# Two fused transformer layers on eight cores: helpers in halves and quarters, and instruction sequences written out in another order

## The chip, the cores and the metric

The kernel runs on the 8 cores of one Trainium2 chip. The 64 sequences of the batch are divided, eight to a core; the cores exchange nothing. Each core has TensorE (PE, matrix products into PSUM), VectorE (DVE), ScalarE (ACT), GpSimd (POOL) and SyncE (SP, which issues every DMA here). The engines run their own instruction lists in order and meet through semaphores.

The metric is the device time of the slowest core. Before the change it is 348.77 us, the median of three runs (348.49 to 350.15).

## The reference

Two layers follow each other on a state x of 128 positions by 128 channels per sequence, with a context of 77 positions.

```python
# layer 0: cross-attention with rotary positions, 16 query heads, 4 key heads of 64; gated MLP
h, kv = rmsnorm(x, ln1_w), rmsnorm(ctx, ln1_w)
q, k, v = rope(h @ Wq), rope(kv @ Wk), kv @ Wv          # 16, 4 and 4 heads
probs = softmax(q @ k.T / 8 + mask)                     # 16 x 128 x 77 per sequence
hidden = x + (probs @ v) @ Wo
y = rmsnorm(hidden, ln2_w)
x = hidden + (silu(y @ Wgate) * (y @ Wup)) @ Wdown

# layer 1: relative attention (XLNet), 16 heads of 64; MLP with relu
q, k, v, r = x @ Wq, ctx @ Wk, ctx @ Wv, position_encoding @ Wr
ac = (q + content_bias) @ k.T
bd = rel_shift((q + position_bias) @ r.T)               # each query row shifted by its position
ef = where(segment, (q + segment_bias) @ seg1, (q + segment_bias) @ seg0)
probs = softmax((ac + bd + ef) / 8 - 1e30 * mask)
z = layernorm(x + (probs @ v) @ Wo)
out = layernorm(z + relu(z @ W1 + b1) @ W2 + b2)
```

## The kernel before

A core takes its eight sequences one after the other through layer 0 and then through layer 1. Everything but the position terms stays in SBUF. Scores of one sequence are 16 heads of 128 by 77, in two halves of eight heads; probabilities are transposed on TensorE in four quarters of four heads.

The order of the work is set by loops over steps. In step t of layer 0 (the function step0 of each engine) the sequences are staggered: the probabilities of sequence t are transposed and weighed, the scores of t + 1 made, the query projection of t + 2 made, and the feed-forward of t - 1 and t - 2 done. The steps of layer 1 (step1) come LAG = 9 steps later. Within a step every engine has one fixed sequence of helper calls, the same in each step but for some that are bound to a step number.

The PSUM banks are shared out by hand. Scores and transposed probabilities use banks 0, 1, 6 and 7 (S_BANKS), the query projection of layer 0 banks 0 and 1, keys and values bank 2, the feed-forward banks 3 and 4, the output projection bank 5. Query projections for layer 1 (project_q1) use 4 and 5 while layer 0 still runs.

The helpers that the text speaks of, in the kernel before:

- Layer 0 on ScalarE: evict_q (both halves of the query, L830), evict_kv (keys and values, L837 and L838), evict_qt and evict_k (transposed query and key, L796 and L790), exps (eight exponentials of one half, L821), evict_probs (L773).
- Layer 0 on VectorE: mask_max (adds the mask, takes the row maximum, L1062 and L1065), normalise (row sums L1071, reciprocal L1073, weighing the probabilities L1075), rope_sin (L1083 and L1084), rope (L1095), silu (L1100, gate times one plus tanh, and L1104, times up).
- Layer 0 on GpSimd: rope_cos (L1379), rope_keys (the key rotation, L1390 to L1394), rstd_mlp (L1414); once each mask_table (L1426) and mask_table_again (L1430).
- TensorE: transpose_q and transpose_k (L412, L405), scores0 (L422), project_q1 (L496), gate_and_up (L465), down0 (L476, L477), project_out0 (L451); in layer 1 scores1 (L545), transpose_probs (L433).
- The position terms of layer 1: TensorE multiplies the queries of four sequences with the relative positions (positions, L513), eight pieces for each group of four sequences; ScalarE and VectorE each evict half of a piece (L888, L1180) into one of two buffers; SyncE stores each pair of pieces to a scratch tensor in DRAM and loads the shifted rows back (load_positions). GpSimd adds a mask table (masked_positions, L1444), VectorE adds the sum to the segment term (add_positions, L1186), and add_max (L1197, L1201) adds that to the scores.
- At the start VectorE makes the small terms (small_terms, biases and their differences) and ScalarE and VectorE share the eviction of the projected relative positions (relative_positions, L863 and L1161, position_products, L874).

The pieces of the first group stand in step 6, behind both halves of the scores of sequence 7. Many waits are not tied to one buffer: pieces_out and layer_out wait for all earlier evictions of a kind.

## Time and profile before

| | before |
|---|---|
| median of 3 runs | 348.77 us |
| profiled execution | 349.07 us |
| its span, slowest core (core 4) | 347.2 us |
| spans of the other cores | 344.3 to 346.7 us |
| TensorE busy | 295.6 us (85%), 2048 matmul records |
| VectorE busy | 242.0 us (70%) |
| ScalarE busy | 213.4 us (61%) |
| GpSimd busy | 131.0 us (38%) |
| mean granted TensorE clock, core 4 | 0.946 |
| chain that ended last | TensorE 57%, VectorE 18%, ScalarE 14%, issue 7% |

### The profile page before, as it was taken

What the parts mean: (1) busy time and instruction counts of PE and PEld (TensorE: products, weight loads), DVE (VectorE), ACT (ScalarE), POOL (GpSimd) and SP (SyncE); (2) the same over time, 40 slices, a digit from 0 to 9 for tenths busy, and PEclk for the clock granted to TensorE, in tenths of its full rate; (3) what the DMA queues carried; (4) which work ended last, traced back from release to release, by engine and by line L of the source; (5) the groups of instructions that cost most, each with busy time, mean ns of one, the idle gap of its engine ahead of it and who ended that gap; (6) DMA issues with size and microseconds to landing.
All of it is one profiled execution on the core that took longest, in us unless ns stands there. A gap on an engine that the chain in (4) does not pass through costs nothing.

```text
span 347.2 us, 6056 instructions; the slowest of 8 cores (344.3 to 347.2 us)
## 1 busy us (share of the span) xinstructions
PE 295.6 (85%) x2048; PEld 256.9 (74%) x2048; DVE 242.0 (70%) x440; ACT 213.4 (61%) x594; POOL 131.0 (38%) x115
## 2 busy tenths in 40 slices
PE   0886988989898989859788997999998989898873
PEld 0675766858596969559685997888898879797863
DVE  3797397686888888876614878573765784868654
ACT  3488797887858585921624135654778577674841
POOL 0627044271818182830006306051242644445031
PEclk9987698999999999969899898999999999999998
DMA  7996010101026100000635300222450303000000
GB/s 160 279 309 153 0 32 2 32 0 32 3 84 166 46 1 9 0 8 28 268 133 185 100 3 0 102 102 116 192 202 2 107 3 110 0 9 9 3 8 25
DMA packets 14934, 26.23 MB, mean 76 GB/s; under 512 B 5507, under 2 KB 10680, under 8 KB 14776
## 3 DMA queue, kind: packets, MB, share of 16 engines
q1 hardware_dynamic: 14904, 25.84, 23.3%
q8 instruction: 17, 0.28, 0.3%
q14 instruction: 13, 0.11, 0.1%
HBM read 16.54 MB, written 9.29 MB: 74 GB/s over the span
## 4 chain that ended last, share of the span: by engine, by line
PE 57%; DVE 18%; ACT 14%; issue 7%; DMA 1%; SPq 1%; POOL 1%; DVEq 0%; POOLq 0%; ACTq 0%
PE ps L545 9%; ACT P L821 8%; PE ps L513 6%; PE ps L422 5%; PE ps L465 5%; PE ps L568 4%; PE ps L496 4%; PE ps L433 4%; DVE RS L1071 3%; PE ps L355 3%; DVE P L1075 2%; PE ps L476 2%; PE ps L85 2%; DVE QB L1083 2%; DVE T L1095 2%
## 5 line engine op out<-in xcount | busy, mean ns | idle before, releaser
L821 ACT ACTIVATE P<-P,MX 128x77 f32<-128x77 f32 x256 | 67.5, 355 | 0.7 <-DVE MX L1201 0.7
L433 PE MATMUL ps<-ident,P 128*77 128x128 f32 x256 | 35.9, 286 | 15.4 <-DVE P L1075 15.2
L773 ACT COPY PT<-ps 77x512 f32<-77x512 f32 x64 | 34.0, 587 | 18.4 <-PE ps L433 18.4
L433 PEld LDWEIGHTS ps<-ident,P 128*77 128x77 f32 x256 | 29.3, 152 | 19.4 <-DVE P L1075 18.8
L1438 POOL TENSOR_TENSOR T<-segf,DS 128x1232 f32<-128x1232 f32 x8 | 18.1, 2266 | 60.8 <-DVE QT L1211 60.8
L1071 DVE TENSOR_REDUCE RS<-P 128x8 f32<-128x616 f32 x32 | 25.3, 791 | 20.1 <-ACT P L821 20.0
L1075 DVE TENSOR_TENSOR P<-P,RS 128x616 f32<-128x616 f32 x32 | 30.7, 958 | 1.1
L782 ACT COPY AT<-ps 128x512 f32<-128x512 f32 x32 | 18.7, 588 | 19.5 <-PE ps L568 13.2
L1197 DVE TENSOR_TENSOR P<-ps,T 128x616 f32<-128x616 f32 x16 | 12.7, 796 | 23.8 <-PE ps L545 23.8
L1448 POOL TENSOR_TENSOR rs<-ve,halfneg 128x1 f32<-128x1 f32 x16 | 13.9, 881 | 33.4 <-DVE ve L1237 33.4
L1379 POOL TENSOR_TENSOR T<-QE,rope_q 128x1024 f32<-128x1024 f32 x7 | 19.2, 2742 | 11.2 <-ACT QE L830 11.2
L1444 POOL TENSOR_TENSOR BD<-BD,WM 128x1232 f32<-128x1232 f32 x8 | 21.4, 2675 | 2.2 <-DMA BD<-bd_scratch 2.2
L1414 POOL TENSOR_TENSOR rs<-ms,halfneg 128x1 f32<-128x1 f32 x8 | 4.8, 602 | 46.1 <-DVE ms L1118 46.1
L888 ACT COPY ev<-ps 128x432 f32<-128x432 f32 x16 | 8.2, 520 | 21.4 <-PE ps L513 21.4
L1062 DVE TENSOR_TENSOR P<-ps,MK 128x616 f32<-128x616 f32 x16 | 12.7, 796 | 12.1 <-PE ps L422 12.0
L422 PE MATMUL ps<-KT,QT 128*128 128x154 f32 x128 | 20.5, 314 | 0.8 <-ACT KT L790 0.8
L412 PEld LDWEIGHTS ps<-ident,T 128*128 128x128 f32 x64 | 8.8, 168 | 15.4 <-DVE T L1095 13.8
L422 PEld LDWEIGHTS ps<-KT,QT 128*128 128x128 f32 x128 | 19.0, 205 | 1.4 <-ACT KT L790 1.2
L412 PE MATMUL ps<-ident,T 128*128 128x128 f32 x64 | 11.1, 330 | 8.2 <-DVE T L1095 8.2
L496 PE MATMUL ps<-x1T,wq 128*128 128x128 f32 x128 | 17.4, 294 | 0.9 <-DVE HT L1104 0.9
L465 PE MATMUL ps<-HNT,wgu 128*128 128x128 f32 x128 | 17.3, 293 | 0.8 <-ACT x1T L800 0.4
L465 PEld LDWEIGHTS ps<-HNT,wgu 128*128 128x128 f32 x128 | 16.8, 207 | 1.6 <-issue 0.6
(157 smaller groups left out, 758.1 us busy)
## 6 DMA issues: line engine op xcount, KB each, us to landing
bd_scratch<-ev SPq DMA_DIRECT2D x32, 216.0 KB, 2.6
BD<-bd_scratch SPq DMA_DIRECT2D x8, 848.5 KB, 5.7
w_scratch<-BD SPq DMA_DIRECT2D x1, 1648.0 KB, 7.3
wo<-in_wo_dram SPq DMA_DIRECT2D x2, 512.0 KB, 7.5
WM<-w_scratch SPq DMA_DIRECT2D x1, 616.0 KB, 5.6
P<-in_wq_dram SPq DMA_DIRECT2D x2, 256.0 KB, 4.8
XT<-in_xT_dram SPq DMA_DIRECT2D x8, 64.0 KB
XC<-in_x_dram SPq DMA_DIRECT2D x8, 64.0 KB
```

The source lines that it names most:

```text
L412: mm = nc.tensor.transpose(ps[:, 6 + k, (c % 4) * S:(c % 4 + 1) * S], QA[:, 2 * c:2 * c + 2, :].rearrange("q u d -> q (u d)"), ident[:, :])
L422: mm = nc.tensor.matmul(ps[:, S_BANKS[2 * k + i // 2], (i % 2) * 2 * C:(i % 2 + 1) * 2 * C], QT0[:, 4 * k + i, :], KT0[:, k, :, :].rearran ...
L433: mm = nc.tensor.transpose(ps[0:C, S_BANKS[n], (slot % 4) * S:(slot % 4 + 1) * S], P[:, slot, :], ident[:, :])
L465: mm = nc.tensor.matmul(ps[:, 3 + k // FC, k % FC * S:(k % FC + 1) * S], wgu[:, k * 128:(k + 1) * 128], HNT[:, :], start=True, stop=True)
L496: mm = nc.tensor.matmul(ps[:, banks[k], i * S:(i + 1) * S], t["wq1"][:, c * 128:(c + 1) * 128], x1T[:, b, :], start=True, stop=True)
L513: mm = nc.tensor.matmul(ps[:, banks[i // 2], (i % 2) * 2 * CW:(i % 2 + 1) * 2 * CW], QT1[group][:, 4 * k + i, GS * tile:GS * (tile + 1), : ...
L545: mm = nc.tensor.matmul(ps[:, S_BANKS[2 * k + i // 2], (i % 2) * 2 * C:(i % 2 + 1) * 2 * C], QT1[f // GB][:, 4 * k + i, :, f % GB], KT1[:, ...
L773: nc.scalar.copy(PT[:, 4 * n:4 * n + 4, :], ps[0:C, S_BANKS[n], :].rearrange("c (n q) -> c n q", n=4)).then_inc(s["pt_out"], 1)
L821: last = nc.scalar.activation(P[:, n, :], P[:, n, :], ACT.Exp, bias=MX[:, n:n + 1])
L1071: nc.vector.tensor_reduce(RS[:, h], P[:, h, :], AX.X, ALU.add).then_inc(s["sum_ready"], 1)
L1075: nc.vector.tensor_tensor(P[:, h, :], P[:, h, :], bcast_last(RS[:, h], C), ALU.mult).then_inc(s["p_normed"], 1)
L1444: nc.gpsimd.tensor_tensor(BD[p][:, :, 0:C], BD[p][:, :, 0:C], WM[:, :, :], ALU.add).then_inc(e["bd_masked"], 1)
```

## The change

The loops over steps are gone. Each engine but SyncE has its helper calls written out one after the other for all eight sequences, and every step has an order of its own. Some helpers are divided so that a half or a quarter can stand by itself:

- exps works on four heads instead of eight; project, evict_q, project_q1 and evict_q1 on one half; the output projection on four of eight blocks (project_out with part 0 or 1); gate_and_up becomes gate and up0; normalise becomes sums and weigh; mask_max becomes mask and row_max; silu becomes gate_times and up_times; rows_and_segments becomes rows_out and segments_out, with their own semaphores (row_ready, x1r_out).
- Waits that a helper carried for every call (buffers free, banks evicted) are dropped where another wait implies them, or stand in the sequence ahead of the one call that needs them.

The matrix products, the vector operations and SyncE's list are the same as before. The core of the diff:

```diff
-            def pieces_out():
-                reach("rb_out", g["rb_out"], issued["r"])
...
-            def project_out0(m):
-                pe.wait_ge(a["at_out"], 2 * (m + 1))
-                at_least(pe, a["hnt_out"], m)
...
+            def project_out(m, part, s):
+                pe.wait_ge(s["at_out"], 2 * m + part + 1)
+                for c in range(4 * part, 4 * part + 4):
+                    mm = nc.tensor.matmul(ps[:, 5 if s is a else 4, 0:H], AT[:, c, :], (wo0 if s is a else t["wo1"])[:, c, :],
+                                          start=(c == 0), stop=(c == CC - 1))
+                mm.then_inc(s["wo_part"], 1)
...
             def transpose_k(f):
-                pe.wait_ge(a["kv_out"], f + 1)
                 pe.wait_ge(a["k_roped"], f + 1)
...
             def scores0(f, k):
                 pe.wait_ge(a["kt_out"], f + 1)
-                pe.wait_ge(a["qt_out"], 2 * (f + 1))
-                if k == 0:
-                    at_least(pe, a["at_out"], 2 * f)
+                pe.wait_ge(a["qt_out"], 2 * f + k + 1)
...
-            def exps(f, k, s):
-                act.wait_ge(s["s_max"], 2 * f + k + 1)
+            def exps(f, q, s):
+                act.wait_ge(s["s_max"], 2 * f + q // 2 + 1)
                 MX = MX0 if s is a else MX1
-                for n in range(8 * k, 8 * k + 8):
+                for n in range(4 * q, 4 * q + 4):
...
-            for step in range(FIRST_STEP, END_STEP):
-                step0(step)
-                step1(step - LAG)
...
+            down0(3)
+            transpose_q(6, 0)
+            transpose_q(6, 1)
+            transpose_k(6)
+            project_q1(2, 0, 4)
+            scores0(6, 0)
...
+            weigh(7, 1, a)
+            gate_times(5)
+            evict_segments(0)
+            up_times(5)
...
```

Three places show how the order moved.

ScalarE at the start, before: the first query (QE) and key (KS, VA) are evicted, then the second x is copied (XS_high), then the transposed query (QT) and key (KT) are evicted.

```order
L830 ACTIVATE QE<-ps,rstd 128x512 x2
L837 ACTIVATE KS<-ps,rstd 77x256
L838 ACTIVATE VA<-ps,rstd 77x256
L756 CAST XS_high<-XT 128x128
L796 COPY QT<-ps 128x512 x2
L790 ACTIVATE KT<-ps,head_of 128x2x77 x2
L863 ACTIVATE RB<-ps,se_of,head_of 128x204 x4
```

ScalarE at the same place now. QT1b at L1114 is position_products.

```order
L1078 ACTIVATE QE<-ps,rstd 128x512 x2
L1006 CAST XS_high<-XT 128x128
L1083 ACTIVATE KS<-ps,rstd 77x256
L1084 ACTIVATE VA<-ps,rstd 77x256
L1048 COPY QT<-ps 128x512
L1114 ACTIVATE QT1b<-ps,dpb 128x204 x2
L1048 COPY QT<-ps 128x512
L1042 ACTIVATE KT<-ps,head_of 128x2x77 x2
```

The copy of the second x moved ahead of the first key's eviction, and position_products moved in between the two evictions of the transposed query.

ScalarE in layer 0, from the exponentials of sequence 5 (P<-P) to the transposed query of sequence 6, before. TH is tanh, PT the transposed probabilities, KS and VA the next keys and values.

```order
L821 ACTIVATE P<-P,MX 128x77 x8
L830 ACTIVATE QE<-ps,rstd 128x512 x2
L821 ACTIVATE P<-P,MX 128x77 x8
L815 ACTIVATE TH<-ps 128x512
L837 ACTIVATE KS<-ps,rstd 77x256
L838 ACTIVATE VA<-ps,rstd 77x256
L773 COPY PT<-ps 77x512 x4
L782 COPY AT<-ps 128x512 x2
L796 COPY QT<-ps 128x512 x2
```

The same stretch now:

```order
L1071 ACTIVATE P<-P,MX 128x77 x8
L1060 COPY HNT<-ps 128x128
L1078 ACTIVATE QE<-ps,rstd 128x512
L1071 ACTIVATE P<-P,MX 128x77 x4
L1078 ACTIVATE QE<-ps,rstd 128x512
L1071 ACTIVATE P<-P,MX 128x77 x4
L1065 ACTIVATE TH<-ps 128x512
L1027 COPY PT<-ps 77x512 x4
L1083 ACTIVATE KS<-ps,rstd 77x256
L1084 ACTIVATE VA<-ps,rstd 77x256
L1031 COPY AT<-ps 128x512 x2
L1048 COPY QT<-ps 128x512
```

Keys and values stood ahead of the four transposed probabilities and stand behind them now; the query's halves are parted by four exponentials.

GpSimd at the end of layer 0, before: rope_cos (T<-QE) and rope_keys (KA, KR) of sequence 7, then mask_table_again (WM<-WM,cmask), rstd_mlp (rs<-ms), masked_positions (BD) and segments (T<-segf).

```order
L1379 TENSOR_TENSOR T<-QE,rope_q 128x1024
L1390 TENSOR_TENSOR KA<-KS,rope_k 77x256
L1391 TENSOR_TENSOR KR<-KS,rope_k 77x4x32
L1392 TENSOR_TENSOR KR<-KS,rope_k 77x4x32
L1394 TENSOR_TENSOR KA<-KA,KR 77x256
L1430 TENSOR_TENSOR WM<-WM,cmask 128x1232
L1414 TENSOR_TENSOR rs<-ms,halfneg 128x1 x2
L1444 TENSOR_TENSOR BD<-BD,WM 128x16x77
L1438 TENSOR_TENSOR T<-segf,DS 128x1232
L1444 TENSOR_TENSOR BD<-BD,WM 128x16x77
L1414 TENSOR_TENSOR rs<-ms,halfneg 128x1
```

The same place now:

```order
L2076 TENSOR_TENSOR T<-QE,rope_q 128x1024
L2087 TENSOR_TENSOR KA<-KS,rope_k 77x256
L2088 TENSOR_TENSOR KR<-KS,rope_k 77x4x32
L2089 TENSOR_TENSOR KR<-KS,rope_k 77x4x32
L2091 TENSOR_TENSOR KA<-KA,KR 77x256
L2108 TENSOR_TENSOR rs<-ms,halfneg 128x1
L2124 TENSOR_TENSOR WM<-WM,cmask 128x1232
L2108 TENSOR_TENSOR rs<-ms,halfneg 128x1
L2130 TENSOR_TENSOR T<-segf,DS 128x1232
L2136 TENSOR_TENSOR BD<-BD,WM 128x16x77
L2108 TENSOR_TENSOR rs<-ms,halfneg 128x1
L2136 TENSOR_TENSOR BD<-BD,WM 128x16x77 x2
```

One rstd_mlp now stands ahead of mask_table_again, segments stands ahead of the first masked_positions, and the last rstd_mlp stands between the first and the later masked_positions.

On TensorE, in the last score step of layer 0, the eight pieces of positions stood in one block behind both halves of scores0; now two stand ahead of the first half, two between the halves and four behind the second.

## Rows read from the trace of the kernel before

**Rows 1.** busy time by stretch, core 4; the second figures count instructions.

```profile
core 4: us, PE busy (x) PEld busy (x) DVE busy (x) ACT busy (x) POOL busy (x), PEclk, DMA share, GB/s
115.18:132.88 17.70, 16.09 (x121) 13.61 (x120) 15.67 (x25) 11.66 (x33) 10.82 (x9) 1.00 0.04 10
...
19.41:132.88 113.47, 100.89 (x666) 82.29 (x667) 88.78 (x145) 87.06 (x242) 54.43 (x51) 0.92 0.22 61
132.88:215.54 82.66, 70.09 (x454) 63.16 (x453) 55.69 (x78) 35.74 (x99) 24.07 (x15) 0.91 0.21 76
215.54:254.86 39.32, 38.50 (x268) 34.56 (x268) 26.31 (x45) 23.89 (x66) 9.43 (x7) 0.97 0.32 122
254.86:347.20 92.34, 78.29 (x635) 71.23 (x634) 59.78 (x149) 57.89 (x173) 35.27 (x29) 0.98 0.12 41
```

**Rows 2.** chain that ended last, one layer-0 step; start us, us, what.

```profile
121.97 2.01 ACT P L821 x8
124.00 0.81 DVE RS L1071
...
125.78 1.22 DVE QB L1083
127.00 0.88 DVE QB L1084
...
130.09 0.70 DVE HT L1104
```

**Rows 3.** costliest lines, ScalarE and GpSimd; busy us, mean ns | idle before us.

```profile
L1379 POOL TENSOR_TENSOR T<-QE,rope_q 128x1024 f32<-128x1024 f32 x7 | 19.2, 2742 | 11.2 <-ACT QE L830 11.2
...
L1394 POOL TENSOR_TENSOR KA<-KA,KR 77x256 f32<-77x256 f32 x8 | 10.3, 1284 | 0.6
...
L830 ACT ACTIVATE QE<-ps,rstd 128x512 f32<-128x512 f32 x16 | 10.1, 679 | 0.8 <-PE ps L87 0.8
...
L1390 POOL TENSOR_TENSOR KA<-KS,rope_k 77x256 f32<-77x256 f32 x8 | 8.9, 1116 | 5.0 <-ACT VA L838 5.0
...
L1391 POOL TENSOR_TENSOR KR<-KS,rope_k 77x128 f32<-77x128 f32 x8 | 7.9, 991 | 0.0
...
L1392 POOL TENSOR_TENSOR KR<-KS,rope_k 77x128 f32<-77x128 f32 x8 | 6.9, 858 | 0.0
```

**Rows 4.** timeline of VectorE, GpSimd, TensorE; start us, us, instruction, [idle before].

```profile
146.99 4.16 DVE L1095 TENSOR_TENSOR T<-T,QB 128x1024 f32<-128x1024 f32 x1
...
190.62 3.80 DVE L1186 TENSOR_TENSOR T<-T,BD 128x1232 f32<-128x1232 f32 x1 [1.30 <-POOL T L1438]
...
147.49 2.57 POOL L1430 TENSOR_TENSOR WM<-WM,cmask 128x1232 f32<-128x1232 f32 x1
...
190.56 2.56 POOL L1444 TENSOR_TENSOR BD<-BD,WM 128x1232 f32<-128x1232 f32 x1
...
151.20 1.97 PE L412 MATMUL ps<-ident,T 128*128 128x128 f32 x8 [4.35 <-DVE T L1095]
```

**Rows 5.** last first-batch pieces (timeline), and layer 1's first scores (chain).

```profile
169.92 4.80 PE L513 MATMUL ps<-RB,QT1a 128*128 128x216 f32 x16 [2.20 <-DVE ev L1180]
...
202.65 1.89 PE ps L545 x8
```

**Rows 6.** query projections after a wait (timeline) and dense (chain).

```profile
153.22 3.42 PE L496 MATMUL ps<-x1T,wq 128*128 128x128 f32 x16
...
197.18 1.79 PE ps L496 x16
```

**Rows 7.** start: scores (chain), copy of x, relative positions (timeline).

```profile
19.41 4.03 PE ps L422 x16
...
41.10 1.05 PE ps L422 x8
...
14.31 0.30 ACT L756 CAST XS_high<-XT 128x128 fp32r<-128x128 f32 x1 [0.34 <-DMA XC<-in_ctx_dram]
...
18.89 1.68 DVE L1161 TENSOR_SCALAR RB<-ps,small,head_of 128x204 f32<-128x204 f32 x4
```

More of the change, by code:

```diff
@@ L885, in evict_positions @@
+            def evict_positions(n, bank):
                 act.wait_ge(e["bd_ready"], n + 1)
@@ new lines, in _ @@
+            evict_kv(0)
+            evict_qt(0, 0)
+            position_products(0)
+            evict_qt(0, 1)
+            evict_k(0)
+            context_high(1)
+            position_products(1)
+            split_high(2)
+            relative_positions(1)
+            evict_kv(1)
+            exps(0, 0, a)
+            exps(0, 1, a)
+            evict_q(1, 0)
+            exps(0, 2, a)
+            evict_q(1, 1)
+            exps(0, 3, a)
+            evict_keys(0, 0, 4)
+            position_products(2)
@@ new lines, in _ @@
+            mask(0, 1)
+            row_max(0, 1, a)
+            sums(0, 0, a)
+            weigh(0, 0, a)
+            sums(0, 1, a)
+            weigh(0, 1, a)
+            rope_sin(1)
+            mean_squares(2)
+            rope(1)
+            relative_positions(3)
+            dve.wait_ge(a["rstd_ready"], 3)
+            mean_squares(3)
+            scaled_queries()
+            mask(1, 0)
+            row_max(1, 0, a)
+            mask(1, 1)
+            row_max(1, 1, a)
+            sums(1, 0, a)
@@ new lines, in _ @@
+            rope_sin(3)
+            rope(3)
+            residual0(1)
+            gate_times(0)
+            up_times(0)
+            mean_mlp(1)
+            mean_squares(4)
+            dve.wait_ge(a["rstd_ready"], 5)
+            mean_squares(5)
+            mask(3, 0)
+            row_max(3, 0, a)
+            mask(3, 1)
+            dve.wait_ge(a["rstd_ready"], 6)
+            mean_squares(6)
+            row_max(3, 1, a)
+            sums(3, 0, a)
+            weigh(3, 0, a)
+            sums(3, 1, a)
@@ new lines, in _ @@
+            weigh(3, 1, a)
+            rope_sin(4)
+            rope(4)
+            bias_columns()
+            gate_times(1)
+            residual0(2)
+            up_times(1)
+            mean_mlp(2)
+            evict_q1(0, 0, 4)
+            evict_q1(0, 1, 5)
+            mask(4, 0)
+            row_max(4, 0, a)
+            mask(4, 1)
+            row_max(4, 1, a)
+            sums(4, 0, a)
+            weigh(4, 0, a)
+            sums(4, 1, a)
+            weigh(4, 1, a)
+            rope_sin(5)
@@ new lines, in _ @@
+            gate_times(2)
+            up_times(2)
+            rope(5)
+            residual0(3)
+            mean_mlp(3)
+            evict_q1(1, 0, 4)
+            mask(5, 0)
+            row_max(5, 0, a)
+            evict_q1(1, 1, 5)
+            mask(5, 1)
+            row_max(5, 1, a)
+            sums(5, 0, a)
+            weigh(5, 0, a)
+            mean_squares(7)
+            sums(5, 1, a)
+            gate_times(3)
+            weigh(5, 1, a)
+            rope_sin(6)
+            residual0(4)
@@ new lines, in _ @@
+            rope(6)
+            up_times(3)
+            mean_mlp(4)
+            evict_q1(2, 0, 4)
+            mask(6, 0)
+            row_max(6, 0, a)
+            evict_q1(2, 1, 5)
+            mask(6, 1)
+            row_max(6, 1, a)
+            sums(6, 0, a)
+            gate_times(4)
+            weigh(6, 0, a)
+            sums(6, 1, a)
+            weigh(6, 1, a)
+            up_times(4)
+            rope_sin(7)
+            residual0(5)
+            rope(7)
+            evict_q1(3, 0, 4)
```

2221 lines of the change are left out of this document (1417 added, 804 removed).

## The prediction

> **What bounds the kernel now.** I read the cores first, then the chain of waits, then four stretches between marks of that chain, and the timeline where a stretch is longer than its work. The stretches [rows 1]: layer 0 in its regular steps, 113.5 us; the passage from layer 0 to layer 1, 82.7; the first layer-1 steps with the second batch of position pieces, 39.3; the rest, 92.3. In a regular layer-0 step of 17.7 us TensorE is busy 16.1 and VectorE 15.7 [rows 1]; no order can take much out of it. The passage is the loose part: TensorE stands idle for 12.6 us in it and has a granted clock of 0.91. So the question is what the new order does in the passage, and what it costs in the steps that were already tight. I walk the new order by hand with durations of the old trace, counting from the first scores of a step.
>
> **The helpers and waits.** The divided helpers issue the same matrix work. No instruction of arithmetic is added or taken away; what changes is where another engine may start (after half of the output projection, after four exponentials). Most removed waits had been met when they were reached. TensorE's list grows from 325 to 396 rows through them. I cost the added waits at nothing, because they lie beside matmuls in flight; without that cover 0.02 us each, the size of a gap between two rows of the chain [rows 2], 1.4 us in all.
>
> **Start.** The first scores stand at 19.41, those of the second sequence at 41.10 [rows 7]. The new order puts ScalarE's copy of the second x, which begins at 14.31 when its load is in, ahead of its eviction of the first keys. And it puts position_products(0), which waits for the small terms, between the two query evictions, while VectorE now does relative_positions(0) (1.68 us, [rows 7]) ahead of the small terms. Old: small terms done at 18.9, when the 1.68 begin; new: about 20.4. Behind the waiting position_products are queued evict_qt, evict_k and with them the first scores: 21.15, 21.75, 22.4, scores at 22.45, 3.0 late. TensorE has projections and pieces of keys to do meanwhile, and the walk reaches the second sequence's scores at 40.7: -0.4.
>
> **Regular layer-0 steps.** One in full, scores0(5,0) = 0. VectorE: half a query eviction to 1.2, mask and row maximum to 2.9. ScalarE: eight exponentials (2.0, [rows 2]) to 4.95, evict_normed 5.2, half of evict_q (0.68, [rows 3]) 5.85, four exponentials 6.85, the other half 7.5, the last four 8.5. VectorE: sums (0.8 and a reciprocal) to 9.55, gate_times 10.2, weigh 11.05, rope_sin (1.2 + 0.9, [rows 2]) 13.15, residual 13.45, rope 14.8, up_times (0.7, [rows 2]) 15.5. TensorE: last quarters of the probabilities 12.0, first values 13.0, second 13.95, then down0(3), which waits for up_times until 15.55, and the query transposes to 17.55. ScalarE: four evictions of probabilities to 12.8 and only then evict_kv, to 13.65. GpSimd: the key rotation, 1.12 + 0.99 + 0.86 + 1.28 = 4.3 us [rows 3], to 18.0. Then transpose_k, evict_k (0.7), and scores0(6,0) at 19.25. In the old order evict_kv stands ahead of the evictions of probabilities and VectorE's chain of rope, gate and up ends last; what is late next is GpSimd's key rotation. The same walk gives for the five steps from the second sequence to the sixth 18.45, 18.7, 18.8, 18.45 and 19.25, together 93.65, against 132.88 - 41.10 = 91.8: +1.9. With 1.4 for VectorE waiting behind rope_cos (below): +3.3.
>
> **Passage.** Four things go. (a) VectorE's rope(7) takes 4.16 us beside mask_table_again on GpSimd, its first layer-1 sum 3.80 beside a masked_positions; TensorE waits 4.35 [rows 4]. What they lose is the length of the GpSimd instruction beside them, 2.57 and 2.56 [rows 4], 5.1 together. The new GpSimd order puts both instructions behind an rstd_mlp that needs later VectorE work. (b) The eight position pieces no longer follow both score halves; scores0(7) goes between them, so that TensorE works while pieces are evicted. (c) The last feed-forwards overlap with query projections. (d) The wait of 4.35 us was followed by query projections at 3.42 us instead of 1.79 [rows 6], at the lower clock.
> Walk from scores0(6,0) = 0: both halves of the first probabilities are weighed by 12.3, rope(7) ends at 16.7, the query eviction that frees banks 4 and 5 at 18.8, pieces 0 and 1 end at 21.8, scores0(7,0) follows, the other half ends at 26.85, the last piece at 33.3. The old last piece ended at 174.72 - 132.88 = 41.8 [rows 5]. Then fourteen half blocks of 0.9 us (16 records take 1.79, [rows 6]), three down0 of 1.1, transposes and values 4.4, and 0.9 of waits: scores1(0,0) at 54.5; the positions that its softmax needs are stored, loaded and masked by 47.5. Old: 202.65 - 132.88 = 69.8 [rows 5]. Then 12.5 to scores1(1,0): mask sums, exponentials and row sums of sequence 0 in series, with the last feed-forward and projection beside them. 67.0 against 82.66: -15.7. I take back 2.0 for one episode of low clock or of a stalled VectorE that I cannot place: -13.7. Bounds: -16 with none, -7 if the stores hold the evictions (each buffer must be stored before the second tile after it is written, and the last two pieces wait 2.2 us in the old trace, [rows 5]).
>
> **Layer 1.** The first stretch: 14.6 to scores1(2,0) and 20.5 to the next, 35.1 against 39.3. TensorE is 98% busy there [rows 1], so only clock (0.97) and waits between busy rows can go; I count 2.7 of the 4.2. For the last stretch the walk gives 91.9 against 92.34: it is full, and a new gap of 2.8 us stands in sequence 6, where the probabilities wait for VectorE's sums. I count +0.6.
>
> **Where a rule is weighed.** Rows 4 show two VectorE sums that end only 1.1 and 1.3 us after the GpSimd instruction beside them has ended. So a weigh that starts during rope_cos (2.74 us, [rows 3]) waits for its end: by the walk 0.7, 0.15 and 0.55 us in three steps, 1.4 in all. If the long sums had another cause, 1.4 falls out here and 5.1 of the passage's gain with it; the sum would be 3.7 worse, 340. The Trainium skill (SBUF — State Buffer, Who interferes with whom) says that a VectorE instruction with two SBUF inputs and a GpSimd instruction that reads SBUF exclude each other, for the whole of the one that came first. Rows 4 agree; the rule speaks against this change in the steps and for it in the passage.
>
> **Sum.** -0.4 + 3.3 - 13.7 - 2.7 + 0.6 = -12.9 us on the profiled execution's 349.07 (span 347.2 and 1.9 around it): 336.2. That execution lies 0.3 above the median of 348.77; rounded up, I forecast 337.
>
> **Rivals.**
> *Key rotation in every step: slower.* Place: transpose_k in layer 0, behind evict_kv and GpSimd. If the rotation starts as late everywhere and the waits behind rope_cos come on top, six steps (second sequence to seventh) take 20.1 instead of 17.7: +14.4, and the 3.0 of the start stay. 349.07 + 3.0 + 14.4 - 13.7 - 2.7 + 0.6 = 350.7, say 351. It decides from 2.2 us a step on. For it: the 4.3 us and the order on ScalarE. Against: the walk finds 0.7 to 1.5.
> *Stores hold the pieces.* The passage gives 7 instead of 13.7: 343; with the start not recovered, 346. Against it: scores now stand between the pieces, so that they follow each other later.
> *Nothing stalls.* No lost episode, no wait behind rope_cos, all 4.2 of layer 1: 349.07 - 0.4 + 1.9 - 15.7 - 4.2 - 0.4 = 330. For it: the low clock follows waits. Against: a walk overlooks waits, it does not invent speed.
> *The new order does not reach the passage.* The waits written ahead of query projections and pieces (q_out, ht_ready, at_out) hold TensorE as long as before; only the stalls of (a) go, -5.1, and with +3.3 and the start's -0.4 the time is 347, with the added waits uncovered 348, no change.
>
> **Chances.** Forecast (332 to 342) 0.56, nothing stalls (under 332) 0.12, stores (342 to 347) 0.12, no change 0.06, key rotation (over 350.5) 0.14. A measurement of this kernel tells 0.5%, 1.7 us, from no change. Faster 0.80, same 0.06, slower 0.14. The range from 328 to 350 leaves out about 0.14 above and 0.05 below; the forecast's own is 332 to 342.
>
> **What would show it.** In the new profile: first scores near 22.5; layer-0 steps of 18.4 to 19.3 us with transpose_k waiting for GpSimd; rope(7) near 1.4 us and no wait of 4 us before its transposes; the last piece some 33 us after scores0(6,0), the first layer-1 scores near 54.5 after it. I am wrong if the passage takes over 75 us, if layer-0 steps stay at 17.7 (then it is faster than I say) or pass 20.

## The result, and the profile after the change

The changed kernel takes 329.68 us (median of four runs, 328.42 to 330.23); the kernel before took 348.91 beside it. The ratio is 0.9438 (0.9401 to 0.9475): 19 us, 5.6% faster, clear of noise.
The page of the changed kernel, busy times and granted clock in 40 slices:

```profile
span 328.2 us, 5770 instructions; the slowest of 8 cores (323.3 to 328.2 us)
...
PE 291.2 (89%) x2048; PEld 251.2 (77%) x2048; DVE 230.8 (70%) x440; ACT 212.3 (65%) x594; POOL 117.7 (36%) x115
...
PEclk9959589799999999999999999999999999999999
```

The same instructions keep VectorE busy 230.8 us instead of 242.0 and GpSimd 117.7 instead of 131.0. Nothing was taken from either; what is gone is time inside instructions. And behind the first 66 us the clock row has no digit under 9.

The stretches of [rows 1], same columns, now from 21.90 (first scores), 44.18 (scores of the second sequence), 134.26 (of the seventh, sequence 6), 199.53 and 234.43 (second and fourth sequence in layer 1):

```profile
core 4: us, PE busy (x) PEld busy (x) DVE busy (x) ACT busy (x) POOL busy (x), PEclk, DMA share, GB/s
21.90:134.26 112.36, 102.72 (x671) 82.19 (x672) 82.97 (x138) 86.36 (x241) 44.86 (x50) 0.93 0.19 55
44.18:134.26 90.08, 82.04 (x572) 66.40 (x572) 69.62 (x114) 68.64 (x192) 36.38 (x39) 0.98 0.13 39
115.74:134.26 18.52, 16.87 (x124) 14.02 (x124) 15.53 (x24) 12.38 (x35) 6.16 (x7) 1.00 0.04 11
134.26:199.53 65.27, 63.48 (x451) 56.93 (x451) 48.87 (x77) 34.89 (x99) 24.37 (x17) 1.00 0.26 96
199.53:234.43 34.90, 34.47 (x242) 31.66 (x242) 20.70 (x38) 21.33 (x60) 7.51 (x4) 1.00 0.32 124
234.43:328.20 93.77, 82.33 (x663) 74.22 (x662) 66.35 (x157) 60.67 (x179) 32.75 (x32) 0.99 0.14 45
```

The fourth row is the passage. TensorE is busy 63.5 of 65.3 us, at the full clock. Before it was busy 70.1 of 82.7 at a granted clock of 0.91 [rows 1]: 10.8 us of idling went, and 6.6 us in which the same matmuls ran longer. Set against the prediction, in us on the slowest core:

| stretch | before | predicted | after | predicted change | measured change |
|---|---|---|---|---|---|
| to the second sequence's scores | 41.10 | 40.7 | 44.18 | -0.4 | +3.1 |
| five layer-0 steps | 91.78 | 95.1 | 90.08 | +3.3 | -1.7 |
| passage | 82.66 | 69.0 | 65.27 | -13.7 | -17.4 |
| first layer-1 stretch | 39.32 | 36.6 | 34.90 | -2.7 | -4.4 |
| the rest | 92.34 | 92.9 | 93.77 | +0.6 | +1.4 |
| span | 347.2 | 334.3 | 328.2 | -12.9 | -19.0 |

The slowest core alone misleads in the first two lines: on the median core the second sequence's scores come 1.7 us earlier, and the five steps keep their length. For what follows the stretches were read on every core, from TensorE's timeline (start of the first half of the scores, some 0.16 us ahead of the chain's mark), and each column is the median of the eight:

| kernel | first scores | second sequence at | five steps | passage (least to most) | first layer-1 stretch | the rest |
|---|---|---|---|---|---|---|
| before | 19.3 | 41.2 | 90.6 | 79.9 (79.0 to 82.6) | 40.1 | 92.5 |
| changed | 20.9 | 39.5 | 90.3 | 65.3 (65.3 to 65.6) | 34.9 | 93.9 |
| changed, again | 21.0 | 39.5 | 90.1 | 65.3 (65.3 to 65.3) | 34.9 | 93.9 |

The passage differs by 3.6 us between cores before, and by 0.3 now: no core falls to the lower clock in it any more.

### The profile page after: what moved, and what is told of

It reads as the page before. It is cut to its first block, busy times and chain, and to the rows that moved or that the text cites. A ratio compares the mean times of both kernels' runs of the same rounds, so it can differ in the third digit from the quotient of the medians.

```text
span 328.2 us, 5770 instructions; the slowest of 8 cores (323.3 to 328.2 us)
## 1 busy us (share of the span) xinstructions
PE 291.2 (89%) x2048; PEld 251.2 (77%) x2048; DVE 230.8 (70%) x440; ACT 212.3 (65%) x594; POOL 117.7 (36%) x115
## 4 chain that ended last, share of the span: by engine, by line
PE 59%; DVE 18%; ACT 13%; issue 6%; DMA 2%; POOL 1%; SPq 1%; POOLq 0%; DVEq 0%; ACTq 0%
PE ps L463 8%; ACT P L1071 7%; PE ps L443 6%; PE ps L380 5%; PE ps L395 5%; PE ps L387 4%; PE ps L479 4%; PE ps L373 4%; PE ps L433 4%; DVE MX L1515 3%; DVE RS L1520 2%; PE ps L318 2%; PE ps L365 2%; DVE P L1527 2%; PE ps L423 2%
## 5 line engine op out<-in xcount | busy, mean ns | idle before, releaser
L1071 ACT ACTIVATE P<-P,MX 128x77 f32<-128x77 f32 x256 | 68.7, 351 | 9.4 <-DVE MX L1515 9.3
L1027 ACT COPY PT<-ps 77x512 f32<-77x512 f32 x64 | 35.3, 585 | 22.1 <-PE ps L380 21.9
L380 PE MATMUL ps<-ident,P 128*77 128x128 f32 x256 | 36.6, 279 | 5.9 <-DVE P L1527 5.8
L1520 DVE TENSOR_REDUCE RS<-P 128x8 f32<-128x616 f32 x32 | 25.3, 790 | 17.4 <-ACT P L1071 17.1
L395 PEld LDWEIGHTS ps<-wo,AT 128*128 128x128 f32 x256 | 31.6, 192 | 3.9 <-ACT HNT L1060 1.6
L395 PE MATMUL ps<-wo,AT 128*128 128x128 f32 x256 | 33.7, 277 | 0.8 <-ACT HNT L1060 0.8
L2076 POOL TENSOR_TENSOR T<-QE,rope_q 128x1024 f32<-128x1024 f32 x7 | 18.0, 2565 | 40.7 <-ACT QE L1078 40.7
L1527 DVE TENSOR_TENSOR P<-P,RS 128x616 f32<-128x616 f32 x32 | 27.9, 871 | 0.8
L1515 DVE TENSOR_REDUCE MX<-P 128x8 f32<-128x616 f32 x32 | 25.4, 794 | 0.9
L2140 POOL TENSOR_TENSOR rs<-ve,halfneg 128x1 f32<-128x1 f32 x16 | 10.0, 622 | 37.3 <-DVE ve L1703 34.2
L1509 DVE TENSOR_TENSOR P<-ps,MK 128x616 f32<-128x616 f32 x16 | 12.7, 797 | 14.1 <-PE ps L373 13.7
L2136 POOL TENSOR_TENSOR BD<-BD,WM 128x1232 f32<-128x1232 f32 x8 | 20.7, 2589 | 1.4 <-DMA BD<-bd_scratch 1.2
L387 PE MATMUL ps<-PT,VA 77*64 77x512 f32 x64 | 18.7, 673 | 1.7 <-ACT PT L1027 1.6
L1048 ACT COPY QT<-ps 128x512 f32<-128x512 f32 x16 | 9.4, 588 | 13.7 <-PE ps L365 13.7
L365 PEld LDWEIGHTS ps<-ident,T 128*128 128x128 f32 x64 | 8.7, 165 | 10.8 <-issue 6.9
```

The lines of the kernel that those rows point to most:

```text
L380: mm = nc.tensor.transpose(ps[0:C, S_BANKS[n], (slot % 4) * S:(slot % 4 + 1) * S], P[:, slot, :], ident[:, :])
L387: mm = nc.tensor.matmul(ps[half(u), k, :], VA0[m % 2][:, 2 * k + u, :], PT[:, 8 * k + u:8 * k + 8:2, :], start=True, stop=True)
L395: mm = nc.tensor.matmul(ps[:, 5 if s is a else 4, 0:H], AT[:, c, :], (wo0 if s is a else t["wo1"])[:, c, :], start=(c == 0), stop=(c == CC ...
L1027: nc.scalar.copy(PT[:, 4 * n:4 * n + 4, :], ps[0:C, S_BANKS[n], :].rearrange("c (n q) -> c n q", n=4)).then_inc(s["pt_out"], 1)
L1071: last = nc.scalar.activation(P[:, n, :], P[:, n, :], ACT.Exp, bias=MX[:, n:n + 1])
L1515: nc.vector.tensor_reduce(MX[:, 8 * k:8 * k + 8], P[:, 8 * k:8 * k + 8, :], AX.X, ALU.max, negate=True).then_inc(s["s_max"], 1)
```

## The experiments

Ratios are against the kernel before on the same chip, with their 95% interval. The changed kernel run once more is the measure for those built on it.

**The changed kernel again**

> The changed kernel once more, unchanged, on the chip of the three runs beside it: 329 to 331 us, its passage (from the first half of the scores of sequence 6 to those of the second sequence of layer 1) 65.2 to 65.6 us on every core.

328.70 us, 0.9421 (0.9383 to 0.9458); the passage as expected.

**GpSimd's order alone, in the kernel before**

```diff
-                if t_ == 5:
+                if t_ == 6:
                     mask_table_again()
...
+                if s == -1:
+                    masked_positions(1, p)
...
-                if 0 < s + 3 < GB:
+                if 1 < s + 3 < GB:
                     masked_positions(s + 3, 1 - p)
```

> The kernel before, with GpSimd's order alone changed: mask_table_again stands behind rstd_mlp(5), and masked_positions(1) behind rstd_mlp(7). Theory 'collision': VectorE's rope(7) takes 1.3 to 1.6 us instead of 4.16 and the first layer-1 sum about 1.4 to 2.0 instead of 3.80; about 5 us fall out of the passage, and up to 3 more where TensorE then works at the higher clock: 341 to 345 us. Rival 'it was not on the path': the sums get short, but the position pieces and their stores take the time back: 347 to 349.

348.81 us, ratio 0.9956 (0.9926 to 0.9987); passage 79.2 (75.6 to 79.7). The timelines of VectorE and TensorE on core 4 of that run (start, us, instruction, idle before in brackets):

```profile
147.12 1.63 DVE L1095 TENSOR_TENSOR T<-T,QB 128x1024 f32<-128x1024 f32 x1
188.62 1.44 DVE L1186 TENSOR_TENSOR T<-T,BD 128x1232 f32<-128x1232 f32 x1 [1.06 <-POOL T L1438]
148.80 1.97 PE L412 MATMUL ps<-ident,T 128*128 128x128 f32 x8 [1.83 <-DVE T L1095]
168.14 4.84 PE L513 MATMUL ps<-RB,QT1a 128*128 128x216 f32 x16 [2.20 <-DVE ev L1180]
173.77 0.30 PE L457 MATMUL ps<-ident,HN 128*128 128x128 f32 x1 [0.79 <-DVE ev L1180]
```

Both sums are short (4.16 to 1.63, 3.80 to 1.44, [rows 4]): the collision theory (a VectorE instruction held up by the GpSimd instruction beside it) holds for the cause. But by the ratio only about 1.5 us of the 5 reach the time. TensorE still waits, 1.83 and 2.20, and the transposes and pieces behind these waits still run slowly: eight transposes take 1.97 us at a granted clock of 0.50, and 1.09 us on core 2 of the same run, where it is 1.00.

**evict_kv alone moved late, in the kernel before**

```diff
                 if active(t):
                     evict_probs(t, a)
+                if t > 0 and active(t + 1):
+                    evict_kv(t + 1, 1 - p)
...
-                if active(t + 2) and t != -1:
+                if active(t + 2) and t == -2:
                     evict_kv(t + 2, p)
```

> The kernel before, with ScalarE's evict_kv alone moved behind the four evictions of probabilities in the regular layer-0 steps. Theory 'the old durations held contention': GpSimd's key rotation then runs when VectorE's rope is over and falls from 4.3 us to about 2.5, VectorE's rope_sin falls from 2.0 to about 1.5, and the steps keep their length or lose up to 1 us each: 343 to 349 us. Rival, the prediction's walk: the rotation ends late and TensorE waits for it before transpose_k, 0.7 to 1.5 us more in each of five or six steps: 352 to 357.

347.74 us, 0.9951 (0.9926 to 0.9976); five steps 92.7 (90.6 before), passage 77.1. GpSimd's key rotation and TensorE's transpose behind it, core 0:

```profile
129.02 0.73 POOL L1392 TENSOR_TENSOR KA<-KS,rope_k 77x256 f32<-77x256 f32 x1 [3.55 <-ACT VA L838]
129.71 0.46 POOL L1393 TENSOR_TENSOR KR<-KS,rope_k 77x128 f32<-77x128 f32 x1
130.12 0.45 POOL L1394 TENSOR_TENSOR KR<-KS,rope_k 77x128 f32<-77x128 f32 x1
130.65 0.72 POOL L1396 TENSOR_TENSOR KA<-KA,KR 77x256 f32<-77x256 f32 x1
131.52 0.32 PE L405 MATMUL ps<-ident,KA 77*128 77x77 f32 x2 [1.09 <-POOL KA L1396]
```

The theory and its rival, the prediction's walk, both get a part. TensorE does wait for the rotation, 1.09 us, and a step grows by 0.4. But the rotation takes 2.36 us, not 4.3, since VectorE's rope is over by then (at 128.85), and in that run rope_sin takes 0.69 + 0.69 instead of 1.22 + 0.88. In the passage mask_table_again then also comes behind rope(7), TensorE's wait there falls from 4.35 us to 0.6, and 2.8 us come back.

**evict_kv put early again, in the changed kernel**

```diff
+            evict_kv(6)
             evict_probs(5, 0, a)
             evict_probs(5, 1, a)
             evict_probs(5, 2, a)
             evict_probs(5, 3, a)
-            evict_kv(6)
```

(likewise for sequences 3, 4 and 5)

> The changed kernel, with evict_kv of sequences 3 to 6 moved ahead of all evictions of probabilities again. Theory 'contention': the rotation goes back beside VectorE's rope and takes 3.5 to 4.3 us instead of 2.4, VectorE loses about 1 us a step, four steps grow by 0.5 to 1 each: 331 to 334 us. Rival, the prediction's walk: the keys come earlier and the steps get shorter by 0.5 to 1: 326 to 328.

330.87 us, 0.9479 (0.9439 to 0.9520); five steps 92.0. The interval of the time overlaps that of the changed kernel; the steps' median is 1.7 to 1.9 us longer, with cores from 90.8 to 92.4 against 88.9 to 91.8. The single steps settle it: from scores0(2,0) to scores0(3,0) the eight cores take 17.8 to 18.0 us instead of 16.6 to 17.4, and from scores0(5,0) to scores0(6,0) 19.0 instead of 18.5; the other steps differ by 0.3 us or less on the median core. So, against the walk, the early place is no gain, and in two steps it costs.

**GpSimd's order in the passage put back, in the changed kernel**

```diff
             rope_keys(7)
+            mask_table_again()
             rstd_mlp(5)
-            mask_table_again()
             rstd_mlp(6)
+            masked_positions(0)
             segments(0)
-            masked_positions(0)
-            rstd_mlp(7)
             masked_positions(1)
+            rstd_mlp(7)
```

> The changed kernel, with GpSimd's order in the passage put back (mask_table_again straight behind the last key rotation, masked_positions(0), segments(0) and masked_positions(1) together). Theory 'collision': rope(7) or its neighbour takes about 2.5 us longer, and the first layer-1 sum too; TensorE waits for the query transposes and falls to the lower clock: 333 to 338 us. Rival 'the new order has work beside it': the long instruction is there, but TensorE has pieces and projections to do: 329 to 331.

333.71 us, 0.9551 (0.9517 to 0.9586); passage 68.7 (67.5 to 71.6). VectorE's rope_sin(7) and first layer-1 sum, the GpSimd instructions beside them, and TensorE, core 7:

```profile
142.01 3.16 DVE L1534 TENSOR_TENSOR QB<-QE,rope_q 128x512 f32<-128x512 f32 x1
142.04 2.58 POOL L2124 TENSOR_TENSOR WM<-WM,cmask 128x1232 f32<-128x1232 f32 x1
146.02 1.16 PE L433 MATMUL ps<-x1T,wq 128*128 128x128 f32 x8 [1.48 <-DVE XP L1560]
181.48 2.59 POOL L2136 TENSOR_TENSOR BD<-BD,WM 128x1232 f32<-128x1232 f32 x1
181.55 3.81 DVE L1665 TENSOR_TENSOR T<-T,BD 128x1232 f32<-128x1232 f32 x1 [0.97 <-POOL T L2130]
```

A multiplication that takes 0.68 us elsewhere takes 3.16 beside the mask table, and the sum 3.81 instead of 1.43. Both collisions came back with GpSimd's order and nothing else, and with them 3.4 us of the passage (2.2 to 6.3 by core). Most of the spread is the clock's: on five cores it stays at 1.00 and the passage takes 67.5 to 69.1, on three it is 0.95 to 0.98 and the passage takes 69.9 to 71.6.

**The pieces in one block behind both score halves, in the changed kernel** (TensorE shown; ScalarE and VectorE likewise)

```diff
-            positions(0, (4, 5))
             pe.wait_ge(a["kt_out"], 8)
-            positions(1, (3, 2))
             pe.wait_ge(a["at_out"], 14)
             scores0(7, 0)
+            scores0(7, 1)
+            positions(0, (4, 5))
+            positions(1, (3, 2))
...
             positions(3, (3, 2))
-            scores0(7, 1)
```

> The changed kernel, with the first eight position pieces in one block behind both halves of scores0(7), on TensorE, ScalarE and VectorE, as in the kernel before. Theory 'interleaving': TensorE waits for the evictions between the pieces again (twice 2.2 us in the kernel before) and runs part of the block at the lower clock; the passage grows from 65.3 to 69 to 72 us and the time to 333 to 337. Rival 'the room comes from the feed-forwards and query projections that were moved': the passage stays within 1.5 us of 65.3, 329 to 331.

331.97 us, 0.9524 (0.9479 to 0.9569); passage 68.4, on two cores 70.1 and 70.2. The same piece on cores 0 and 4:

```profile
159.37 3.19 PE L443 MATMUL ps<-RB,QT1a 128*128 128x216 f32 x16 [2.11 <-DVE ev L1659]
...
162.76 4.87 PE L443 MATMUL ps<-RB,QT1a 128*128 128x216 f32 x16 [2.11 <-DVE ev L1659]
```

The wait of the kernel before is back, 2.11 us. Behind it the piece takes 3.19 us on core 0, at a granted clock of 1.00, and 4.87 on core 4, at 0.65. Interleaving is worth 3.2 us, slightly under the lower end of what I expected.

**The order behind the pieces put back, in the changed kernel.** TensorE, ScalarE and VectorE do feed-forward, output projection, probabilities, values and query projection one after the other, as before:

```diff
-            transpose_probs(7, 0, a)
-            pe.wait_ge(e["bd_out_dve"], 7)
+            pe.wait_ge(e["bd_out_dve"], 8)
+            pe.wait_ge(e["bd_out_act"], 8)
             transpose_normed0(5)
-            transpose_probs(7, 1, a)
-            pe.wait_ge(e["bd_out_act"], 8)
             down0(4)
-            up0(5)
+            pe.wait_ge(a["hnt_out"], 6)
             pe.wait_ge(a["x1t_out"], 5)
             gate(5)
-            transpose_probs(7, 2, a)
-            segments_out(0)
+            up0(5)
             project_out(6, 0, a)
             project_out(6, 1, a)
+            segments_out(0)
             pe.wait_ge(e["ds_ready"], 1)
             rows_out(0)
+            transpose_probs(7, 0, a)
+            transpose_probs(7, 1, a)
+            transpose_probs(7, 2, a)
+            transpose_probs(7, 3, a)
+            weigh_values0(7, 0)
+            weigh_values0(7, 1)
             down0(5)
-            transpose_probs(7, 3, a)
             project_q1(4, 0, 4)
...
```

> The changed kernel, with the part between the last of the first eight position pieces and the first scores of layer 1 in the order of the kernel before on TensorE, ScalarE and VectorE (feed-forward, output projection, probabilities, values, query projection one after the other, not interleaved). Theory 'overlap': TensorE waits again for VectorE's query evictions and the feed-forward's chain; the passage grows from 65.3 to 67 or 69 us, the time from 328.7 to 331 or 333. Rival 'only the collisions and the pieces count': the passage stays within 1 us, 328.5 to 330.

334.40 us, 0.9573 (0.9524 to 0.9622); passage 70.7 (69.1 to 70.8). It is the largest part, 5.5 us, and above the 67 to 69 that I had written down for the passage. On the three cores whose clock stays at 1.00 the passage takes 69.1 to 69.3, on the other five (0.98) 70.7 to 70.8; so 3.8 us come without the clock. TensorE waits again where it waited before: core 0 of the kernel before, then core 0 of this run:

```profile
172.81 0.30 PE L457 MATMUL ps<-ident,HN 128*128 128x128 f32 x1 [0.79 <-DVE ev L1180]
186.76 0.30 PE L457 MATMUL ps<-ident,HN 128*128 128x128 f32 x1 [1.29 <-DVE QT1b L1173]
...
163.72 0.33 PE L401 MATMUL ps<-ident,HN 128*128 128x128 f32 x1 [1.44 <-DVE ev L1658]
178.12 0.33 PE L401 MATMUL ps<-ident,HN 128*128 128x128 f32 x1 [1.19 <-DVE QT1b L1651]
178.90 1.13 PE L408 MATMUL ps<-HNT,wgu 128*128 128x128 f32 x8 [0.45 <-ACT HNT L1059]
```

The first of these waits is for all eight of VectorE's halves of the pieces, where the changed kernel waits for seven; a part of the 5.5 us may be this wait and not the order. The Trainium skill (Perfetto Trace Analysis, Optimization Strategy) says that interleaving may pay where the most-contended engine changes from one stretch to the next. The run shows what parting the stretches costs; that another engine than TensorE is the busiest in one of them, no row here shows.

**All three together** (the three diffs above, applied at once)

> The changed kernel, with all three parts of the passage undone together: GpSimd's order (alone 3.4 us in the passage), the pieces in one block (alone 3.2) and the order behind the pieces. If the three add up, the passage takes 73 to 76 us and the time is 337 to 340. If they feed each other through the lower clock, the passage comes near the 79.9 of the kernel before, 341 to 345. If something else in the new steps carries the gain, it stays under 72.

340.49 us, 0.9772 (0.9744 to 0.9801); passage 76.4 (75.2 to 76.9). The single parts, 3.4 + 3.2 + 5.5, make 12.0; together they cost 11.1. So they nearly add up, and no large part comes from their feeding each other. Of the 14.6 us that the passage lost on the median core, 11.1 are accounted for. The other 3.5 were not tested; the order ahead of the pieces is still the new one in that run.

**Two waits made whole again, in the changed order**

```diff
             def scores0(f, k):
-                pe.wait_ge(a["qt_out"], 2 * f + k + 1)
+                pe.wait_ge(a["qt_out"], 2 * f + (k + 1 if f in (5, 7) else 2))
...
             def project_out(m, part, s):
-                pe.wait_ge(s["at_out"], 2 * m + part + 1)
+                pe.wait_ge(s["at_out"], 2 * m + 2)
```

> The changed kernel in its order, with two divided waits made whole again: both parts of an output projection wait for both halves of the weighed values, and both halves of the scores wait for both evictions of the transposed query, except for sequences 5 and 7, where the order doesn't allow it. Theory 'the order carries the gain, not the finer waits': 328.5 to 330. Rival: the finer waits let TensorE start earlier in each step: 331 to 334.

335.81 us, 0.9629 (0.9607 to 0.9652): my theory fell. The order doesn't carry the gain alone. The five steps take 93.1 (3.1 more), the passage 66.1, the last stretch 96.0 (2.1 more). TensorE of core 1, in layer 0 and in layer 1:

```profile
75.95 1.29 PE L373 MATMUL ps<-KT,QT 128*128 128x154 f32 x8 [1.98 <-ACT QT L1048]
94.79 2.33 PE L373 MATMUL ps<-KT,QT 128*128 128x154 f32 x16 [0.39 <-ACT QT L1048]
...
256.24 1.16 PE L395 MATMUL ps<-wo,AT 128*128 128x128 f32 x8 [0.69 <-ACT AT L1031]
286.82 1.16 PE L395 MATMUL ps<-wo,AT 128*128 128x128 f32 x8 [0.43 <-ACT AT L1031]
```

None of these waits is in the changed kernel. In the new order other work of ScalarE stands between the two halves of an eviction, so a wait for both halves waits for that work too: order and finer waits belong together.

**The old order at the start, in the changed kernel**

```diff
-            split_high(1)
             evict_kv(0)
+            split_high(1)
             evict_qt(0, 0)
-            position_products(0)
             evict_qt(0, 1)
             evict_k(0)
             context_high(1)
+            act.wait_ge(g["rb_out"], 1)
+            position_products(0)
...
-            relative_positions(0)
             small_terms()
+            relative_positions(0)
...
             project(1, 1)
+            pe.wait_ge(g["pb_out"], 1)
             project_relative(3)
```

> The changed kernel, with ScalarE's and VectorE's order at the start as before (keys evicted ahead of the second x, small terms ahead of the relative positions, position_products(0) behind evict_k(0)). Theory, the prediction's: the first scores come 1.5 to 3 us earlier, but the second sequence's stay where they are, since TensorE has the same work to do by then: 329 to 331 us. Rival: the start carries through, 326.5 to 328.

328.99 us, 0.9421 (0.9389 to 0.9453), equal to the changed kernel. The first scores come at 19.6 us instead of 21.0, the second sequence's at 39.1 against 39.5.

**Three instructions moved that stand beside a long GpSimd instruction.** Three rows of the changed kernel stand out; the same instructions took 0.42, 0.17 and 0.35 us in the kernel before. VectorE, core 4:

```profile
50.92 2.58 DVE L1605 TENSOR_SCALAR wd<-wd 128x512 f32<-128x512 f32 x1
123.68 1.87 DVE L1576 TENSOR_SCALAR ms<-ss 128x2 f32<-128x2 f32 x1
241.71 2.60 DVE L1716 SCALAR_TENSOR_TENSOR HN<-QT,rs,rows 128x128 f32<-128x128 f32 x1 [0.31 <-POOL rs L2140]
```

Beside them ran GpSimd's rope_cos, rope_cos and masked_positions:

```profile
50.33 2.88 POOL L2076 TENSOR_TENSOR T<-QE,rope_q 128x1024 f32<-128x1024 f32 x1 [10.30 <-ACT QE L1078]
123.17 2.36 POOL L2076 TENSOR_TENSOR T<-QE,rope_q 128x1024 f32<-128x1024 f32 x1 [7.85 <-ACT QE L1078]
241.58 2.59 POOL L2136 TENSOR_TENSOR BD<-BD,WM 128x1232 f32<-128x1232 f32 x1
```

```diff
-            scaled_down()
             residual0(0)
...
             scaled_gate_and_up()
+            scaled_down()
...
-            mean_squares(7)
             sums(5, 1, a)
...
             mean_mlp(4)
+            mean_squares(7)
...
-            masked_positions(4)
-            masked_positions(5)
             residual_bias(1)
+            masked_positions(4)
+            masked_positions(5)
```

> The changed kernel, with three instructions moved that stand in its trace beside a long GpSimd instruction: VectorE's scaling of wd (2.58 us beside rope_cos) behind mean_mlp(0), mean_squares(7) (its last part 1.87 us beside rope_cos) behind mean_mlp(4), and GpSimd's masked_positions(4) behind residual_bias(1) (VectorE's normed takes 2.60 beside it). Theory 'collision': each gives back 0.7 to 1.5 us of TensorE's waiting, 326 to 328 us. Rival 'TensorE is full there': 329 to 330.

325.15 us, 0.9273 (0.9231 to 0.9314); five steps 85.5 instead of 90.1, the last stretch 93.2 instead of 93.9, the passage 66.2. It beats both kernels, but 'collision' is not what the run shows of the first two moves. Only normed is short again (0.35 us). The other two, core 7:

```profile
59.35 2.26 DVE L1605 TENSOR_SCALAR wd<-wd 128x512 f32<-128x512 f32 x1
128.92 2.86 DVE L1576 TENSOR_SCALAR ms<-ss 128x2 f32<-128x2 f32 x1
```

The scaling of wd now has four short GpSimd instructions beside it, and mean_squares(7) an rstd_mlp of 0.55 us and mask_table of 2.25. Together they take 5.1 us, against 4.5 in the changed kernel, and still the steps are 4.6 us shorter: 3.2 of it from scores0(1,0) to scores0(2,0), 1.3 from scores0(5,0) to scores0(6,0). In the changed kernel both rows stand, in full, in the chain that ended last (read on cores 0, 4 and 7). Here the scaling stands in it no more, and mean_squares(7) comes so late that it delays the passage, by 0.9 us, and not the step. So what these two moves gave is a shorter chain; their collisions did not end. mean_squares(7) was moved once more:

```diff
             row_max(5, 1, a)
+            mean_squares(7)
             sums(5, 0, a)
...
             mean_mlp(4)
-            mean_squares(7)
```

> As the kernel with three moves (325.2 us), but mean_squares(7) stands ahead of sums(5,0), clear of GpSimd's rope_cos and of mask_table, beside which it took 2.86 us there. Theory 'collision': the step of sequence 6 and the passage lose another 1 to 1.5 us, 322.5 to 324.5. Rival: its 1.0 us now delays the first weighing and with it TensorE: 325 to 326.5.

324.63 us, 0.9304 (0.9278 to 0.9331). The passage is back at 65.3, the steps stay (85.8), and the time can't be told from the run before: most cores of this profile started late (second sequence's scores at 41.8, against 39.7). The gain of this one move is not shown in the time. In the stretches it is: mean_squares(7) takes 0.17 us there, and against the three moves the passage is 0.9 us shorter and the step from scores0(5,0) to scores0(6,0) 0.3 longer.

## Why the prediction was right or wrong, step by step

The side was right and the size too small: 337 forecast, 329.7 measured, inside the range (328 to 350) but outside the forecast's own (332 to 342). The 337 came from 336.2, and the 0.3 by which the profiled execution lies above the median was to come off, not to be rounded up. "Nothing stalls" (330, chance 0.12) has the number, and its mechanism in part: the lost episode of low clock did not come, and all of the 4.2 us in layer 1 did. But VectorE did stall behind rope_cos, and that its sum meets the time is luck: on the profiled core the start came 3.5 us worse and the steps 3.6 us better than it has them.

**Start: the wait was right, the recovery hidden on this core.** The first scores stood at 21.90 (22.45 predicted). The median core reached the second sequence's scores at 39.5 (40.7 predicted), and with the old start order it is nearly the same (39.1). Core 4 came at 44.0, because it ran at the lower clock there; the term of -0.4 leaves that out. The windows of core 4 and of core 7 between these two marks:

```profile
21.90:44.18 22.28, 20.68 (x101) 15.79 (x102) 13.35 (x24) 17.72 (x51) 8.48 (x11) 0.74 0.42 120
...
20.41:38.71 18.30, 16.93 (x100) 13.68 (x101) 13.31 (x24) 16.92 (x49) 7.88 (x11) 1.00 0.54 185
```

The same matmuls take 20.7 us on one and 16.9 on the other.

**Layer-0 steps: the step that failed.** +3.3 was predicted, -1.7 came (-0.3 on the median core). The walk has GpSimd's key rotation end last. The term was sized by GpSimd's key rotation at 4.3 us and by rope_sin at 1.22 + 0.88, both from [rows 2, 3]. These rows were not prices. In the kernel before, the two ran beside each other, and each row holds the time that one waited for the other; the run with evict_kv alone moved shows it, as both get short there. The old trace held the price too: the shortest records of the rotation's four rows are 0.72, 0.45, 0.45 and 0.74 us. Moved apart, they take in the step that I walked (GpSimd, core 4):

```profile
130.38 0.73 POOL L2087 TENSOR_TENSOR KA<-KS,rope_k 77x256 f32<-77x256 f32 x1 [4.85 <-ACT VA L1084]
131.07 0.50 POOL L2088 TENSOR_TENSOR KR<-KS,rope_k 77x128 f32<-77x128 f32 x1
131.53 0.46 POOL L2089 TENSOR_TENSOR KR<-KS,rope_k 77x128 f32<-77x128 f32 x1
132.07 0.73 POOL L2091 TENSOR_TENSOR KA<-KA,KR 77x256 f32<-77x256 f32 x1
```

2.4 us together. The rotation began 14.8 us into the step (13.65 in the walk) and ended at 17.2 instead of 18.0; scores0(6,0) followed after 18.5 us, not 19.25.

The path was wrong as well. Behind the second sequence's scores no transpose_k waits for GpSimd on any core, and no row of GpSimd stands in the chain up to scores0(6,0). In the step that I walked the chain goes through VectorE (core 4, start, us, what):

```profile
123.68 1.87 DVE ms L1576
...
129.07 1.22 DVE T L1546
130.28 0.61 DVE HT L1555
...
130.94 1.16 PE ps L423 x8
```

That my mark for up_times, 15.5, came at 15.3 is luck: the weighing ended 1.1 us later than walked, behind a mean_squares(7) of 1.87 us, and rope_sin took 1.3 us instead of 2.1. The other four steps are on record only as lengths. For all five the walk has 18.45, 18.7, 18.8, 18.45 and 19.25, and the median core took 20.2, 16.6, 18.3, 16.7 and 18.5. The first holds the scaling of wd; which marks failed in the second and the fourth, where I was furthest off, stays open. The sign of what I read out of evict_kv's move was wrong too: in the new order the late place costs nothing and the early one does. And these steps were not too tight to be shortened: with two VectorE instructions moved they took 85.5 us together.

**The 1.4 us behind rope_cos: right mechanism, wrong instructions.** The weighings were hardly caught: on core 4 one of them in the five steps starts during rope_cos, and it takes 1.00 us instead of 0.80. What was caught was mean_squares(7) and the scaling of wd, together about 3.9 us over what they took before, and both stand in the chain. The Trainium skill (SBUF — State Buffer, Who interferes with whom) lists tensor_scalar, where its operands meet certain conditions, beside the two-input instructions among those that can take the ports that VectorE shares with GpSimd; the rows of 1.87 and 2.58 agree. I had weighed only the half of that rule on two inputs.

**The added waits at nothing: no run prices them, and what I said of the removed ones does not carry over.** I wrote that most removed waits had been met when they were reached. For two of them the old trace agrees: behind the first sequence no scores0 waits for a transposed query on any core, and of the output projections only the last one of layer 1 waits for weighed values, 0.42 us. In the new order they would not be met: made whole again, these two cost 3.1 us in the steps and 2.1 in the last stretch. My walk let halves start early without counting what that is worth.

**Passage: every mark within 2 us, the deduction wrong.** From scores0(6,0): last piece ended at 31.6 (33.3 predicted), first layer-1 scores at 53.0 (54.5), those of the next sequence at 65.3 (67.0). The 2.0 us that I took back for one more episode of low clock did not occur: the clock is 1.00. The parts were mis-sized: (a), the collisions, for which I put 5.1, is worth 3.4 in the new order and less in the old one, where the pieces' waits remain; (b) is worth 3.2; (c), for which I gave no price of its own, is with the rest of the order behind the pieces the largest, 5.5. rope(7) took 1.21 us and TensorE had no wait before its transposes, as I said it would. The rival with the stores did not come about: of the first group one piece waits on two cores, 0.27 and 0.48 us, and none on the others. VectorE's rope(7), then TensorE:

```profile
147.70 1.21 DVE L1546 TENSOR_TENSOR T<-T,QB 128x1024 f32<-128x1024 f32 x1
...
150.66 1.09 PE L365 MATMUL ps<-ident,T 128*128 128x128 f32 x8
151.59 3.09 PE L443 MATMUL ps<-RB,QT1a 128*128 128x216 f32 x16
...
159.53 6.19 PE L443 MATMUL ps<-RB,QT1a 128*128 128x216 f32 x32
```

**Layer 1: the walk of the first stretch right, the discount not.** 35.1 was walked for the first stretch and 34.9 came; I had taken only 2.7 of 4.2. Part of it is no gain: the stretch holds fewer matmul records (242 against 268) and the next one more (663 against 635), which fits the +1.4 at the end (+0.6 predicted). The gap of 2.8 us that I saw in sequence 6 did not come: TensorE's longest waits in the last stretch are 1.48 and 1.32 us, both behind 319 us. No run undoes the new order of layer 1, so what in it gave the 4.4 us stays open.

In sum, against -12.9: start +3.5, steps -5.0, passage -3.7, layer 1 -0.9, together -6.1, and -19.0 is what was measured.

## What to carry to other kernels

A duration in a trace is a duration among its neighbours: before it is used as a price in another order, look at the fastest record of the same form, and at what stood beside the slow ones. A walk through the new order that gave a passage to 2 us on every mark should not have a flat sum for the unknown taken off; the unknown belongs in the range. And after a large re-ordering the cheapest next gain is a list of the instructions that take several times their shortest record and stand in the chain that ended last: three such rows moved took the ratio from 0.942 to 0.927 here, though two of them stayed long.

## What the runs showed of the hardware

- A tiny VectorE instruction can wait as long as a large one: TENSOR_SCALAR on 128x2 elements took 0.17 us elsewhere, 1.87 beside rope_cos and 2.86 beside an rstd_mlp of 0.55 and a mask_table of 2.25 that followed each other. The time stands inside the instruction's row, not as idle time, so no list of waits shows it.
- The same wait of TensorE is followed by the lower clock on one core and not on another: 2.11 us of idling, then the same piece in 3.19 us at a granted clock of 1.00 or in 4.87 at 0.65, in one execution. With 1.8 us of idling in 65 no core fell, and the passage came within 0.3 us on all eight.
- The start keeps that spread. The second sequence's scores stood between 38.0 and 44.8 us on the cores of the changed kernel and of the two with moves, so the slowest core can be just the one whose start ran at the lower clock: core 4 of the changed kernel (granted clock 0.74 there) and core 7 of the kernel with three moves (0.65).
